# Router weights centred ahead of the split of z's weights, three idle products for eight, first low half on VectorE

**Profile.** How to read it: one execution, slowest core, us unless ns; L and a number is a source line. 1 busy time by engine, 2 the same in 40 slices (tenths; PEclk the granted TensorE clock), 3 DMA queues, 4 the chain that set the end, 5 groups by cost and what they waited for, 6 DMA issues and landing times.

```text
span 181.6 us, 4061 instructions
## 1 busy us (share of the span) xinstructions
PE 147.1 (81%) x919; PEld 132.4 (73%) x919; DVE 129.9 (72%) x571; ACT 116.0 (64%) x390; POOL 97.2 (54%) x113
## 2 busy tenths in 40 slices
PE   2659999899999998979867997999999999960000
PEld 2659999899999997978747766888888888830000
DVE  3753545999999999997797995777777777793000
ACT  2301477488879795969773745777887788789000
POOL 5502210017483837282828445868877777777740
PEclk9965999999999999999999999999999999995555
DMA  5979999967998994638772452667775012123200
GB/s 189 239 117 321 350 239 265 364 229 169 252 299 276 295 319 137 121 118 174 219 194 89 146 176 87 188 193 221 223 226 155 30 68 67 50 72 111 87 13 0
DMA packets 20795, 32.18 MB, mean 177 GB/s; under 512 B 3103, under 2 KB 15649, under 8 KB 20772
## 3 DMA queue, kind: packets, MB, share of 16 engines
q1 hardware_dynamic: 14992, 18.31, 33.4%
q0 software_dynamic: 4560, 12.62, 24.3%
q10 hardware_dynamic: 1220, 1.00, 3.1%
HBM read 18.11 MB, written 10.53 MB: 158 GB/s over the span
## 4 chain that ended last, share of the span: by engine, by line
PE 28%; issue 21%; POOL 20%; DVE 15%; DMA 7%; ACT 3%; POOLq 1%; SPq 1%; DVEq 0%; ACTq 0%
PE ps L1043 18%; POOL out L527 14%; POOL sorted_rows L488 3%; DVE x1p L655 3%; DMA wz<-in_wdbc 3%; POOL frs L522 3%; PE ps L1048 2%; DVE stats L672 2%; PE ps L1076 1%; DMA sorted_rows<-rows,dest 1%; DMA out<-fout,token 1%; PE ps L1018 1%; DMA fr<-sorted_rows 1%; DVE wz_hi L579 1%; PE ps L1091 1%
## 5 line engine op out<-in xcount | busy, mean ns | idle before, releaser
L488 POOL DMA_INDIRECT sorted_rows<-rows,dest x32 | 32.4, 1012 | 44.2 <-ACT rows L327 29.0
L527 POOL DMA_INDIRECT out<-fout,token x39 | 38.8, 994 | 15.7 <-issue 8.6
L1167 PE MATMUL ps<-w_gu,fxt 128*128 x156 | 40.1, 380 | 0.0
L1167 PEld LDWEIGHTS ps<-w_gu,fxt 128*128 128x128 f32 x156 | 29.4, 190 | 3.9
L1158 PE MATMUL ps<-w_dn,hidt 128*128 x78 | 24.6, 397 | 1.2 <-ACT hidt L394 1.2
L399 ACT ACTIVATE silu_g<-ps,fr 128x128 f32<-128x128 f32 x39 | 14.3, 368 | 16.8 <-PE ps L1167 16.8
L414 ACT ACTIVATE fout<-x2p,fnm,frs 128x256 f32<-128x256 f32 x39 | 22.5, 589 | 1.4 <-DVE fnm L976 1.3
L308 ACT ACTIVATE az<-ps 128x256 f32<-128x256 f32 x32 | 11.9, 379 | 17.3 <-PE ps L1048 17.3
L987 DVE SCALAR_TENSOR_TENSOR hid<-ps,fr,silu_g 128x128 f32<-128x128 f32 x39 | 13.6, 348 | 10.8 <-ACT silu_g L399 10.8
L327 ACT ACTIVATE rows<-x1p,nmr,rstd 128x256 f32<-128x256 f32 x32 | 18.7, 598 | 0.3 <-DVE nmr L695 0.3
L1043 PE MATMUL ps<-wz_hi,xh 128*128 128x306 f32 x64 | 16.3, 337 | 0.7 <-DVE wz_lo L580 0.7
(11 more groups left out here) (174 smaller groups left out, 352.9 us busy)
## 6 DMA issues: line engine op xcount, KB each, us to landing
fr<-sorted_rows SPq DMA_DIRECT2D x39, 129.0 KB, 2.8
xts<-in_xt SPq DMA_DIRECT2D x8, 512.0 KB, 9.9
xbo<-in_x SPq DMA_DIRECT2D x8, 512.0 KB, 9.8
xbo<-bo_rows POOLq DMA_DIRECT2D x8, 512.0 KB, 8.3
w_gu<-in_wgu SPq DMA_DIRECT2D x8, 256.0 KB, 5.4
sorted_rows<-empty_row SPq DMA_DIRECT2D x8, 129.0 KB
w_dn<-in_wdn SPq DMA_DIRECT2D x8, 128.0 KB, 8.2
out<-fout,token POOLq DMA_INDIRECT x39, 2.4
```

Of the source, the lines that this page charges most:

```text
L488: pool.indirect_dma_start(sorted_rows[:, :], bass.IndirectOffsetOnAxis(dest[:, k.slot, b:b + 1], axis=0), rows[:, k.slot, b, :], None).the ...
L527: pool.indirect_dma_start(out[:, :], bass.IndirectOffsetOnAxis(token[:, half, i:i + 1], axis=0), fout[:, old % RO, :], None, bounds_check= ...
L1167: mm = pe.matmul(gu_slot(cur), fxt[:, cur % RT, kc, :], w_gu[:, bass.ds(experts[cur], 1), kc, :].rearrange("p a n -> p (a n)"), start=(kc ...
```

**Starting point.**

| | us |
|---|---|
| median of 3 runs (lowest, highest) | 183.19 (182.79, 186.21) |
| the profiled execution: its own time | 183.35 |
| the profiled execution: span | 181.6 |
| busy in the span: PE, PEld, DVE | 147.1, 132.4, 129.9 |
| busy in the span: ACT, POOL | 116.0, 97.2 |

**Reference program.**

```python
delta = softplus(x @ Wd + bd);  dbar = mean(delta, -1)
Bt, Ct = x @ Wb + bb, x @ Wc + bc
hs = scan(h * (1 - dbar) + dbar * Bt * sigmoid(mean(A, 0)))
x = layernorm(x + (sum(hs * Ct, -1) * x) @ Wo + bo)
logits = x @ gate_w.T            # 8 experts, the largest one is taken
x = layernorm(x + expert_sel(x * sigmoid(top_logit)))
```

**Patch.** VectorE centres the router weights first (gwt_c, bogw and the copy into `wz`), then splits the 288 loaded columns, then makes the low half of the first `x`, which GpSimd made before; the split of the 288 biases moves behind the last split of `wz`. The counts of the waits follow the new order: TensorE's first z product now waits for nine steps instead of ten. TensorE's idle products go from eight to three.

```diff
--- before.py
+++ after.py
@@ -219,10 +219,6 @@
                 end = nc.s_assert_within(engine.value_load(ends_i[0:1, e:e + 1]), 0, E * REGION * P,
                                          skip_runtime_bounds_check_because="a region's first row plus at most every token")
                 engine.dma_start(sorted_rows[bass.ds(end, P), :], empty_row[:, :]).then_inc(pads_stored, 16)
-
-        def on_idle_pool(k):
-
-            return isinstance(k.n, int) and k.n == 0
 
         block = ctx.enter_context(nc.Block())
 
@@ -459,13 +455,6 @@
             pool.affine_select(out=batch_sel[:, :], in_=batch_sel[:, :], compare_op=ALU.is_ge, fill=0.0, base=N - 1,
                                pattern=[[N, NB]], channel_multiplier=-1).then_inc(consts_ready, 1)
 
-            def split_lo(k):
-                pool.wait_ge(xh_ready, k.n + 1)
-                pool.tensor_tensor(xl[:, k.slot, :, :], xts[:, k.slot, :, :], xh[:, k.slot, :, :].bitcast(fp32), ALU.subtract)\
-                    .then_inc(xl_ready, 1)
-
-            split_lo(Step(0, 0, R1))
-
             def rstd_of(k):
                 pool.wait_ge(var_ready, k.n + 1)
                 wait(pool, norm_ready, (k.n - 1) * NB)
@@ -565,7 +554,6 @@
 
             def split_lo(k):
                 dve.wait_ge(xh_ready, k.n + 1)
-                dve.wait_ge(xl_ready, k.n)
                 dve.tensor_tensor(xl[:, k.slot, :, :], xts[:, k.slot, :, :], xh[:, k.slot, :, :].bitcast(fp32), ALU.subtract)\
                    .then_inc(xl_ready, 1)
 
@@ -587,10 +575,6 @@
                 dve.tensor_copy(bias_hl[0:1, lo:hi], bias_f[0:1, lo:hi]).then_inc(setup_dve, 1)
 
             split_hi(Step(0, 0, R1))
-            dve.wait_ge(wz_loaded, 16)
-            split_weights(wz_hi[:, :, 0:G0], wz_lo[:, :, 0:G0], wz[:, :, 0:G0])
-            dve.wait_ge(bias_loaded, 16)
-            split_bias(0, G0)
 
             dve.wait_ge(gate_loaded, 16)
             dve.wait_ge(setup_mm, 1)
@@ -599,13 +583,18 @@
             dve.wait_ge(centred, KC)
             for kc in range(KC):
                 dve.tensor_scalar(bogw[:, kc, :], gwt_c[:, kc, :], bo_col[:, kc:kc + 1], None, ALU.mult).then_inc(setup_dve, 1)
+            dve.wait_ge(wz_loaded, 16)
             dve.tensor_copy(wz[:, :, G0:G0 + E], gwt_c[:, :, :]).then_inc(setup_dve, 1)
+            split_weights(wz_hi[:, :, 0:G0], wz_lo[:, :, 0:G0], wz[:, :, 0:G0])
+            split_lo(Step(0, 0, R1))
             dve.wait_ge(setup_mm, 2)
             link(dve.tensor_copy(wz[:, :, G0 + E:S0], ps[:, 0:KC, 0:E]))
-            dve.wait_ge(setup_dve, 9)
+            dve.wait_ge(setup_dve, 7)
             dve.wait_ge(wd_summed, KC + 1)
             split_weights(wz_hi[:, :, G0:ZS], wz_lo[:, :, G0:ZS], wz[:, :, G0:ZS])
 
+            dve.wait_ge(bias_loaded, 16)
+            split_bias(0, G0)
             link(dve.tensor_copy(bias_f[0:2, G0:G0 + E], ps[0:2, 3, 0:E]))
             split_bias(G0, ZS)
 
@@ -863,7 +852,7 @@
                 if prev:
                     places(p1)
                 listing(1)
-                if split_here(ff) and not on_idle_pool(ff):
+                if split_here(ff):
                     split_lo(ff)
                 listing(2)
                 if prev:
@@ -1019,7 +1008,7 @@
 
 
             pe.wait_ge(consts_ready, 13)
-            warm_up(8, 5)
+            warm_up(3, 5)
             pe.wait_ge(gate_loaded, 16)
             for jc in range(KC):
                 mm = pe.matmul(ps[:, 2, 0:E], ones[:, :], gwt_f[:, jc, :], start=(jc == 0), stop=(jc == KC - 1))
@@ -1028,11 +1017,11 @@
             for ic in range(KC):
                 for jc in range(KC):
                     pe.matmul(ps[:, ic, 0:E], wot_f[:, jc, ic * P:(ic + 1) * P], gwt_c[:, jc, :], start=(jc == 0), stop=(jc == KC - 1))
-            pe.wait_ge(setup_dve, 8)
+            pe.wait_ge(setup_dve, 6)
             for jc in range(KC):
                 mm = pe.matmul(ps[:, 3, 0:E], ones[:, :], bogw[:, jc, :], start=(jc == 0), stop=(jc == KC - 1))
             mm.then_inc(setup_mm, 1)
-            pe.wait_ge(setup_dve, 10)
+            pe.wait_ge(setup_dve, 9)
 
             def products(dst, k, b, w_hi, w_lo, bias):
```

**Predicted.** The prediction took the serial 14 us setup, then TensorE almost alone to about 30 us, as the bound. The first z product starts 3.6 us earlier, less 0.1 us for loads: 183.2 - 3.5 = 179.7 us, range 178.2 to 181.9 us.

**Effect.** The edit saved 1.1% of the run time.

The changed kernel took 181.11 us (median of 6, 180.41 to 182.93) against 183.18 us before (median of 6, 182.79 to 186.21). The ratio is 0.9885, with a 95% interval of 0.9837 to 0.9933: faster, by 1.15%, and less than the 3.5 us forecast. Ratios here leave out executions over 1.5% above the fastest of their kernel, as before's 186.21 us.

A forecast was written before the change was run, and what follows sets the result against it.

The forecast's parts named there:

- the 3.5 us forecast: Whole kernel: predicted gain, 183.2 - 3.5 = 179.7 us.
- The sum for the setup: Serial first 14 us: VectorE's steps added up, putting the first z product at about 9.85 us instead of 13.43 us.
- centring at about 5.9 us: Setup on VectorE: gwt_c, run at 10.05 us before, could start when its column sum is ready, at about 5.9 us.
- the cast of wz_hi at 0.45 us: Setup on VectorE: with GpSimd idle, this cast was to take 0.45 us instead of 1.94 us.
- the low half at 1.23 us on VectorE: Setup: VectorE takes on xl from GpSimd, 1.23 us, done at 9.2 us.
- the bias ready as TensorE needs it: Setup: the bias, 1.7 us more on VectorE, there at 11.6 us, just when the first six products need it.
- the small products of the router weights at 2.4 us: Setup on TensorE: 2.4 us from 6.2 us, done at 8.6 us, so VectorE's copy of them would not wait.
- two reasons: Serial setup: two things leave the chain, centring's wait behind the big split and the wz_hi cast's slowness beside GpSimd.
- GpSimd's subtraction beside the cast: Setup: wz_hi's cast takes 1.94 us while GpSimd makes xl; 0.45 us expected with GpSimd idle.
- nearly all should reach the end: Behind the first z product: nearly all of its 3.6 us shift reaches the end, since residuals and scatters follow TensorE.
- 0.1 us off for loads: Load of chunk 2: starts 1.3 us later but has some slack, so 0.1 us is taken off the gain.
- way to the other side: TensorE's clock rises as late as before (17.5 us) and loads hold the first chunks, giving back 3 us: 182.7 us.

**Why the prediction was right in its mechanism and too high in its gain.**

**The main cause.** The kernel is faster because TensorE, which works almost without a gap from its first z product to 30 us, starts that product 3.63 us earlier (9.80 instead of 13.43 us in the profiles). A second profile of each setup, in kernels that differ from these two only behind 90 us, has 9.97 and 12.88 us, so the shift is 2.9 to 3.6 us. Of the 3.63 us, 2.75 us are left at the first chunk's residual, 2.62 us at the first load of sorted rows, 2.44 us at the last chunk's residual and 0.26 us at the first store of output; the medians show 2.07 us. In these profiles TensorE's clock took most of what is missing, at two places. The three fastest of the six executions (180.41 to 180.65 us) lie 2.5 to 2.8 us under before's median, about what is left when the clock does not fall at the second place; that reading is an estimate, as none of them was profiled.

**The sum for the setup came out, with one term helped by luck.** It had the first z product at about 9.85 us, from centring at about 5.9 us (measured 6.06), the cast of wz_hi at 0.45 us (0.46) and the low half at 1.23 us on VectorE (1.22). It had the bias ready as TensorE needs it (TensorE waited 0.17 us). It took the small products of the router weights at 2.4 us, as before, where the clock was at full rate for a part of them; behind only three idle products they took 2.73 us (6.35 to 9.08 us). That cost nothing, because VectorE was just then done with the low half, at 9.07 us.

**Its two reasons are not additive.** The prediction named two things that leave the serial setup, the early centring and GpSimd's subtraction beside the cast, and did not price them apart. With the low half alone moved to VectorE, and the old order and the eight idle products kept, the first z product came at 10.75 us, already 2.68 us early: 1.48 us from the cast, 0.3 us from an earlier load, 0.9 us from faster small products. With everything but that move it came at 9.96 us, against 9.80 us for the whole change, and the ratio to before was 0.988 (0.9806 to 0.9954) against 0.9885. In the new order the subtraction on GpSimd holds up a small instruction (1.81 us instead of 0.37 us for bogw) while VectorE is spared 1.22 us, so the move is neutral. The fewer idle products count because centring now leads: with eight again VectorE waited 2.11 us for the column sum and the first z product was at 11.25 us. That is 0.5 us behind the old order with the same eight idle products and the low half on VectorE (10.75 us), so the new order gains only together with the three idle products.

On the contention the Trainium skill, SBUF — State Buffer, Who interferes with whom, says that GpSimd and a VectorE instruction in a two-port mode, such as a cast or a tensor_scalar, hold a shared pair of ports in turn, each for its whole instruction. The traces agree in the main: in the kernel before, the cast that began at 6.36 us ended at 8.30 us, 0.31 us behind the end of GpSimd's subtraction (7.99 us), a little less than the 0.46 us that it takes alone; with the low half back on GpSimd in the new order, bogw ended 0.16 us behind the subtraction (8.14 and 7.98 us).

**The step that failed is "nearly all should reach the end".** The prediction let all behind the first z product move by one amount, with 0.1 us off for loads. First, products reached full rate only 2.2 us earlier (15.4 instead of 17.6 us), since TensorE ran at the half rate for 5.6 us behind its first z product instead of 4.1 us. The first chunk's z and wo products took it 6.18 us (9.80 to 15.98 us) instead of 5.41 us (13.43 to 18.84 us). Of these 0.77 us, 0.17 us is the wait for the bias; the other 0.6 us is three pairs of wo products more at the slow rate, 0.43 us from one pair to the next instead of 0.24 us. Another 0.1 us is gone by the first residual, whose lead is 2.75 us. The moment of the rise differs between executions of one setup: with instructions unchanged up to 90 us, another execution had full rate from 13.8 us and its first residual at 27.50 instead of 28.18 us, and the setup of before had full rate from 17.6 and from 18.2 us. Filling TensorE's small gaps in the setup with two more idle products did not move it in the profile taken (15.5 us). The Trainium skill, TensorE: Matmul & The Clock Gate, Part 1: The HAM clock gate, says that the same kernel meets the rise at different matmuls from run to run. The traces agree: 13.8 and 15.4 us are two executions of one setup.

Second, TensorE's clock falls to 1.2 GHz behind an idle stretch of 2.0 to 2.2 us near 93 us in some executions and not in others. In the profiled execution of the changed kernel it was 0.50 from 93.9 to 100.8 us, and the lead went from 2.44 us at the last chunk's residual to 0.26 us at the first store of output. That part of the kernel takes 21.65 to 21.67 us in the four profiles without a fall, of both setups, and 23.27 to 23.85 us in the four with one, so the fall costs 1.6 to 2.2 us. With the idle stretch of the changed kernel filled by eight idle products, six executions took 180.14 to 181.54 us, and none reached the 182.93 us of the changed kernel; their median of 181.13 us, no better than the 181.11 us without them, shows that this fall is not all of the spread. Both losses are absent in one profile, that of the kernel with the low half back on GpSimd: full rate came 4.3 us behind the first z product, the clock did not fall at 93 us, and the span is 178.0 us, 3.6 us under before's 181.6 us. So the 3.5 us were the gain of an execution whose clock takes nothing back, and the prediction took that for the likeliest case.

Third, the 0.1 us taken off for loads can be too little. In the execution with the earliest first residual (27.50 us) VectorE waited 1.19 us for the x of the fourth chunk, and the lead over before went from 3.43 us at the first chunk's residual to 2.18 us at the second's. In the changed kernel's own profile such a wait was 0.19 us and cost no lead, and with the low half back on GpSimd it was 0.45 us, also without a loss.

The prediction's way to the other side, a rise as late as 17.5 us with loads holding the first chunks, did not come in the profile of the changed kernel: its rise was at 15.4 us.

**What stays open.** The kernel before with the same stretch filled still had six of twelve executions at 184.45 to 185.77 us beside six at 182.94 to 183.58 us. Four of the slower six have a mean granted clock of 0.953 to 0.958, where the faster six have 0.932 to 0.935, so their TensorE went another way through the setup, or its records did; no such execution was profiled, and the reason is argued, not shown. The six executions with the idle stretch filled spread from 180.14 to 181.54 us, and which of the rise and the loads makes that spread was seen in one profile only. In how many of the unprofiled executions the clock fell is not known, nor what decides whether it falls; nor where 0.31 us of lead went between the first chunk's residual and the last's. Nor were the new order and the three idle products tried each alone on the kernel before.

**What to carry to other kernels.**

Where one engine works through a serial setup, let the short chain that passes through another engine go first and the bulk work fill its wait, and see that the other engine is free by then: with eight idle products ahead, the new order was 0.5 us later than the old one. An edit that removed a cost in the old order may be worth nothing in the new one, so price two edits together and apart. A start that comes earlier by a known amount is a bound on the gain: look whether TensorE's clock has risen by then, and whether an idle stretch further on lets it fall. Compare executions in which that fall is alike before reading a difference of one per cent from two medians.

**What the runs showed of the hardware.**

- The granted clock in the profile is 1.00 from the start of the changed kernel, yet pairs of z products take 0.71 us there and 0.45 us behind 16.7 us, and pairs of wo products 0.60 us at 14.98 us and 0.41 us at 15.40 us. The first rise does not show in that column; the length of equal products does.
- Eight idle products (3.5 to 3.8 us) raise the clock only for the small products behind them: these took 1.50 us in two profiles with eight, 1.84 and 2.40 us in two more, against 2.73 us with three (6.35 to 9.08 us), and the clock was 0.50 again from 9.9 to 11.3 us on, before z began.
- Whether the clock falls behind an idle stretch of 2.0 to 2.2 us is not a matter of the stretch alone: it kept 1.00 in the profiles of before and of the kernel with the low half back on GpSimd, and fell to 0.50 in four others, for 6.8 us twice and for 3.4 us twice.
- VectorE instructions on 8 columns (0.37 us for two) took 1.81 us beside one GpSimd subtraction of 2.35 us.
